# Cross-attention and feed-forward kernel: first tokens normalised in the key stage, value products set between key products

**Profile.** One profiled execution on the slowest core, in us unless ns is written; L12 is line 12 of the kernel. 1 busy time (PEld: TensorE's weight loads), 2 busy tenths in 40 slices (PEclk: granted clock), 3 DMA queues, 4 the chain that ended last, 5 costly groups with the idle time before them and its releaser, 6 DMA issues.

```text
span 2066.2 us, 25963 instructions
## 1 busy us (share of the span) xinstructions
PE 1793.3 (87%) x7070; PEld 937.9 (45%) x7071; DVE 1262.2 (61%) x2693; ACT 825.8 (40%) x1550; POOL 720.5 (35%) x656
## 2 busy tenths in 40 slices
PE   5599999999976579999998689999999986599997
PEld 3245445554543434444444345445554445444443
DVE  5757676776552889999996545544555334634343
ACT  3054455445543855445453323343333443211110
POOL 2154355435544026666667131212212014411111
PEclk8789999999997579999999889999999997599999
DMA  5110110100001289000001000000000006422220
GB/s 162 41 29 16 37 30 14 31 17 10 7 10 40 75 308 371 2 0 0 0 0 41 6 0 1 1 0 1 1 1 0 1 1 273 152 79 73 83 83 28
DMA packets 57215, 104.56 MB, mean 51 GB/s; under 512 B 14382, under 2 KB 18478, under 8 KB 55216
## 3 DMA queue, kind: packets, MB, share of 16 engines
q1 hardware_dynamic: 51456, 86.75, 12.8%
q0 software_dynamic: 5680, 16.85, 2.1%
HBM read 51.60 MB, written 53.82 MB: 51 GB/s over the span
## 4 chain that ended last, share of the span: by engine, by line
PE 64%; DVE 12%; issue 11%; POOL 6%; ACT 5%; DMA 0%; DVEq 0%; ACTq 0%; POOLq 0%; SPq 0%
PE bank L541 10%; PE bank L1569 7%; PE bank L1585 4%; PE bank L1144 3%; DVE mtmp L880 3%; PE bank L629 3%; PE bank L621 3%; PE bank L588 3%; PE bank L625 2%; PE bank L655 2%; PE bank L656 2%; PE bank L665 2%; PE bank L1162 2%; PE bank L1128 2%; PE bank L558 2%
## 5 line engine op out<-in xcount | busy, mean ns | idle before, releaser
L541 PE MATMUL bank<-xnT,wq 128*128 128x512 f32 x512 | 250.3, 624 | 4.3 <-DVE mtmp L880 1.5
L353 POOL TENSOR_TENSOR probs<-probs,mk_a 128x512 f32<-128x512 f32 x128 | 162.8, 1298 | 178.9 <-ACT probs L756 178.8
L541 PEld LDWEIGHTS bank<-xnT,wq 128*128 128x128 f32 x512 | 92.7, 195 | 124.0 <-issue 112.5
L1569 PE MATMUL bank<-w_in,mxT 128*128 x312 | 142.6, 600 | 2.2 <-DVE mxT L1635 2.2
L378 POOL TENSOR_TENSOR rcl<-rc,rch 128x256 fp32r<-128x256 f32 x32 | 23.3, 729 | 343.6 <-ACT rch L822 343.6
L621 PE MATMUL bank<-probs,va 128*32 128x512 f32 x512 | 126.8, 613 | 11.5 <-ACT probs L765 9.8
L758 ACT ACTIVATE probs<-bank 128x512 f32<-128x512 f32 x160 | 87.8, 597 | 115.2 <-PE bank L594 87.0
L856 DVE SCALAR_TENSOR_TENSOR ql<-bank,bq,qh 128x512 fp32r<-128x512 f32 x32 | 24.0, 751 | 175.9 <-ACT qh L741 174.9
L1302 DVE MATCH_REPLACE8 Wk<-m,Wk 128x512 f32<-128x512 f32 x192 | 128.3, 676 | 0.0
L756 ACT ACTIVATE probs<-bank 128x512 f32<-128x512 f32 x160 | 88.3, 596 | 92.9 <-PE bank L594 81.9
L625 PE MATMUL bank<-probs,one_a 128*32 128x512 f32 x512 | 125.0, 613 | 0.0
(11 more groups left out here) (253 smaller groups left out, 3925.6 us busy)
## 6 DMA issues: line engine op xcount, KB each, us to landing
sorted_tokens<-lb SPq DMA_DIRECT2D x3, 8514.0 KB, 48.5
x_res<-sorted_tokens SPq DMA_DIRECT2D x39, 258.0 KB, 2.7
sorted_tokens<-lb SPq DMA_DIRECT2D x1, 8772.0 KB, 57.7
x_res<-in_x SPq DMA_DIRECT2D x8, 1024.0 KB, 5.3
w_in<-in_w_in SPq DMA_DIRECT2D x8, 1024.0 KB, 15.1
w_down<-in_w_down SPq DMA_DIRECT2D x8, 512.0 KB, 15.7
mk_t<-in_mask SPq DMA_DIRECT2D x8, 308.0 KB, 3.0
wk<-in_wk SPq DMA_DIRECT2D x2, 1024.0 KB, 9.2
```

The lines of the kernel that those rows point to most:

```text
L353: pool.tensor_tensor(pr[:, u % 10, :], pr[:, u % 10, :], (mk_a if j < 4 else mk_b)[:], ALU.add)\
L541: mm = pe.matmul(qm(u)[:], wq[:, c, P * q:P * q + P], xnT[:, c, :], start=(c == 0), stop=(c == C - 1), skip_group_check=True)
L1569: mm = pe.matmul(bank[2 + j][:], txT[:, j, P * c:P * c + P], w_in_sb[:, bass.ds(e * (C * D) + c * D, D)], start=(c == 0), stop=(c == C - 1))
```

**Timings so far.**

| what | value |
|---|---|
| time, median of 3 (lowest to highest) | 2066.71 us (2065.72 to 2067.2) |
| profiled execution's own time | 2068.03 us |
| its span | 2066.2 us |
| busy share PE, DVE, ACT, POOL | 87%, 61%, 40%, 35% |
| chain that ended last: PE, DVE, issue, POOL, ACT | 64%, 12%, 11%, 6%, 5% |

**Reference program.**

```python
def _L0_xattn_ref(query_input, source_input, bias, wq, wk, wv, wo):
    q = jnp.einsum('bfd,dnh->bfnh', query_input, wq)
    k = jnp.einsum('btd,dnh->btnh', source_input, wk)
    v = jnp.einsum('btd,dnh->btnh', source_input, wv)
    q = q * HEAD_DIM ** (-0.5)
    logits = jnp.einsum('btnh,bfnh->bnft', k, q) + bias
    weights = jax.nn.softmax(logits, axis=-1)
    attn = jnp.einsum('bnft,btnh->bfnh', weights, v)
    return jnp.einsum('bfnh,nhd->bfd', attn, wo)
...
x = x + _L0_xattn_ref(_layernorm(x, axis=-1), ctx_1024, mask, wq, wk, wv, wo)
x = x + _L0_ffn_ref(_layernorm(x, axis=-1), ...)
x = x + _L1_xattn_ref(_layernorm(x, axis=-1), ctx_1024, ctx_1024, ...)
x = x + _L1_ffn_ref(_layernorm(x, axis=-1), ...)
```

**Patch.** In `load_kv` of layer 0 the tokens of group 0 are loaded before the value weights, and the value weights signal on a semaphore of their own (`wv_in`). Statistics, scale and normalising of group 0 move from `ahead` into the key and value stage of both layers: statistics ahead of VectorE's first key unit, scale at the end of GpSimd's setup, normalising after VectorE's first key unit. Products of the first value set of a batch come after its second key unit, those of the second set after its fourth; VectorE's copies follow the same order. A placeholder over `xn` keeps the key stage's buffers off it. The four padding memsets stay where they were.

```diff
+        work.enter_context(nc.sbuf_tensor("past_xn", [P, GT, D], F32))
         kf = work.enter_context(nc.sbuf_tensor("kf", [P, 2, KEYS], F32))
-        work.enter_context(nc.sbuf_tensor("beyond", [P, 11026], F32))
+        work.enter_context(nc.sbuf_tensor("beyond", [P, 8978], F32))
...
             cp.then_inc(sem("selected"), 1)
+            token_scale(pool, layer, 0)
             pool.sem_inc(sem("kv_over"), 1)
...
             def ahead(g, b):
-                rstd(g)
+                bias(g)
                 rstd(g + 1)
...
         def pe_kv(pe, layer):
             pe.wait_ge(sem("k_in"), (layer + 1) * 32)
             pe.wait_ge(sem("const"), 4)
-            for b in range(B):
-                for q in range(QUADS):
-                    u = b * QUADS + q
-                    pe.wait_ge(sem("kT_free"), layer * 8 + u + 1)
+            for u in range(B * QUADS):
+                b, q = u // QUADS, u % QUADS
+                pe.wait_ge(sem("kT_free"), layer * 8 + u + 1)
+                for c in range(C):
+                    mm = pe.matmul(bank[u % 2][:, 0:KEYS], wk[:, c, P * q:P * q + P], ctx_sb[:, b, c, :],
+                                   start=(c == 0), stop=(c == C - 1))
+                mm.then_inc(sem("kT_done"), 1)
+                if q == 1:
+                    pe.wait_ge(sem("wv_in"), (layer + 1) * 16)
+                    pe.wait_ge(sem("v_free"), layer * 4 + 2 * b + 2)
                     for c in range(C):
-                        mm = pe.matmul(bank[u % 2][:, 0:KEYS], wk[:, c, P * q:P * q + P], ctx_sb[:, b, c, :],
-                                       start=(c == 0), stop=(c == C - 1))
-                    mm.then_inc(sem("kT_done"), 1)
-            pe.wait_ge(sem("v_in"), (layer + 1) * 16 * (1 + 4 * C))
-            for b in range(B):
...
+                        mm = pe.matmul(bank[4][:], ctx_sb[:, b, c, 0:KA], wv[:, c, :], start=(c == 0),
+                                       stop=(c == C - 1))
+                    mm.then_inc(sem("v_done"), 1)
+                if q == 3:
+                    pe.wait_ge(sem("v_in"), (layer + 1) * 16 * 4 * C)
+                    for c in range(C):
+                        mm = pe.matmul(bank[5][:], ctx_b[:, b, c, :], wv[:, c, :], start=(c == 0), stop=(c == C - 1))
+                    mm.then_inc(sem("v_done"), 1)
...
         def dve_kv(dve, layer):
...
+            token_stats(dve, layer, 0)
             for u in range(B * QUADS):
                 U = layer * B * QUADS + u
+                b = u // QUADS
                 dve.wait_ge(sem("k_hi"), U + 1)
...
                 lo.then_inc(sem("k_split"), 1)
-            for b in range(B):
-                dve.wait_ge(sem("v_done"), layer * 4 + 2 * b + 1)
...
+                if u == 0:
+                    token_normalise(dve, layer, 0, False)
+                if u % QUADS == 1:
+                    dve.wait_ge(sem("v_done"), layer * 4 + 2 * b + 1)
...
+                if u % QUADS == 3:
+                    dve.wait_ge(sem("v_done"), layer * 4 + 2 * b + 2)
...
             def ahead(g, b):
-                stats(g)
-                normalise(g, False)
                 for q in range(QUADS):
...
                 sp.dma_start(wk[:], w[0].rearrange("(p c) n -> p c n", c=C)).then_inc(sem("k_in"), 16)
-                sp.dma_start(wv[:], w[1].rearrange("(p c) n -> p c n", c=C)).then_inc(sem("v_in"), 16)
+                if layer == 0:
+                    sp.dma_start(xr[:, 0:GT, :], x_tiles[:, 0:GT, :]).then_inc(sem("x_in"), 16)
+                sp.dma_start(wv[:], w[1].rearrange("(p c) n -> p c n", c=C)).then_inc(sem("wv_in"), 16)
...
             load_kv(0)
-            sp.dma_start(xr[:, 0:GT, :], x_tiles[:, 0:GT, :]).then_inc(sem("x_in"), 16)
             load_qo(0)
```

More of the change, by code:

```diff
@@ L330, in hold, with token_scale, bias @@
             eng.sem_inc(sem("held"), 1)
+        def token_scale(pool, layer, g):
+            G = layer * GROUPS + g
+            pool.wait_ge(sem("a_mv"), at(ATT, "a_mv", G, GT))
+            pool.tensor_tensor(ve[:], mv[:, :, 1], eps_c[:, 0:GT], ALU.add).then_inc(sem("a_ve"), 1)
+            pool.wait_ge(sem("a_ve"), at(ATT, "a_ve", G, 1))
+            pool.tensor_tensor(rs[:], ve[:], expo[:, 0:GT], ALU.pow).then_inc(sem("a_rs"), 1)
         def pool_att(pool, layer):
-            def rstd(g):
+            def bias(g):
                 G = layer * GROUPS + g
[L336 to L339, removed]
                 if layer == 1:
@@ L345, in rstd @@
                         .then_inc(sem("a_xb"), 1)
+            def rstd(g):
+                token_scale(pool, layer, g)
+                bias(g)
             def add_mask(g, q):
@@ L409, in pe_kv @@
             pe.wait_ge(sem("const"), 4)
-            for b in range(B):
-                for q in range(QUADS):
-                    u = b * QUADS + q
-                    pe.wait_ge(sem("kT_free"), layer * 8 + u + 1)
-                    for c in range(C):
-                        mm = pe.matmul(bank[u % 2][:, 0:KEYS], wk[:, c, P * q:P * q + P], ctx_sb[:, b, c, :],
-                                       start=(c == 0), stop=(c == C - 1))
-                    mm.then_inc(sem("kT_done"), 1)
-            pe.wait_ge(sem("v_in"), (layer + 1) * 16 * (1 + 4 * C))
-            for b in range(B):
[L420 to L426, removed]
+            for u in range(B * QUADS):
[8 more added lines that the diff above has]
+                    pe.wait_ge(sem("v_free"), layer * 4 + 2 * b + 2)
+                    for c in range(C):
+                        mm = pe.matmul(bank[4][:], ctx_sb[:, b, c, 0:KA], wv[:, c, :], start=(c == 0),
[6 more added lines that the diff above has]
+                    mm.then_inc(sem("v_done"), 1)
             pe.sem_inc(sem("kv_over"), 1)
@@ L447, in act_kv, with token_stats, token_normalise @@
             act.sem_inc(sem("kv_over"), 1)
+        def token_stats(dve, layer, g):
+            if layer == 0:
+                dve.wait_ge(sem("x_in"), 16 * g + 16)
+            G = layer * GROUPS + g
+            for t in range(GT):
+                dve.bn_stats(bn[:, t, :], tile_of(xr, g, t)).then_inc(sem("a_bn"), 1)
+            for t in range(GT):
+                hold(dve, "a_bn", at(ATT, "a_bn", G, t + 1))
+                dve.bn_aggr(mv[:, t, :], bn[:, t, :]).then_inc(sem("a_mv"), 1)
+        def token_normalise(dve, layer, g, after=True):
+            G = layer * GROUPS + g
+            hold(dve, "a_rs", at(ATT, "a_rs", G, 1))
+            for t in range(GT):
+                if after:
+                    hold(dve, "a_tp", at(ATT, "a_tp", G - 1, t + 1))
+                dve.tensor_scalar(xn[:, t, :], tile_of(xr, g, t), mv[:, t, 0:1], rs[:, t:t + 1],
+                                  ALU.subtract, ALU.mult).then_inc(sem("a_xn"), 1)
         def dve_kv(dve, layer):
@@ L468, in dve_kv @@
                 lo.then_inc(sem("k_split"), 1)
-            for b in range(B):
-                dve.wait_ge(sem("v_done"), layer * 4 + 2 * b + 1)
[L471 to L479, removed]
+                if u == 0:
+                    token_normalise(dve, layer, 0, False)
+                if u % QUADS == 1:
+                    dve.wait_ge(sem("v_done"), layer * 4 + 2 * b + 1)
                     if layer == 0:
-                        cp = dve.tensor_copy(dst, src)
+                        dve.tensor_copy(va[:, b, :], bank[4][:]).then_inc(sem("v_free"), 1)
                     else:
-                        cp = dve.tensor_tensor(dst, src, bv[rows, :].rearrange("p (q n) -> p q n", q=QUADS)
-                                               [:, :, KB * j:KB * j + KB], ALU.add)
-                cp.then_inc(sem("v_free"), 1)
+                        dve.tensor_tensor(va[:, b, :], bank[4][:], bv[:], ALU.add).then_inc(sem("v_free"), 1)
+                if u % QUADS == 3:
+                    dve.wait_ge(sem("v_done"), layer * 4 + 2 * b + 2)
+                    for j in range(4):
+                        rows = slice(KB * j, KB * j + KB)
+                        dst = vb[rows, b, :, KB * j:KB * j + KB]
+                        src = bank[5][rows, :].rearrange("p (q n) -> p q n", q=QUADS)[:, :, KB * j:KB * j + KB]
+                        if layer == 0:
+                            cp = dve.tensor_copy(dst, src)
+                        else:
+                            cp = dve.tensor_tensor(dst, src, bv[rows, :].rearrange("p (q n) -> p q n", q=QUADS)
+                                                   [:, :, KB * j:KB * j + KB], ALU.add)
+                    cp.then_inc(sem("v_free"), 1)
             dve.wait_ge(sem("v_free"), 2 + 4 * (layer + 1))
@@ L833, in stats, with normalise @@
             def stats(g):
[L834 to L850, removed]
+                token_stats(dve, layer, g)
+            def normalise(g):
+                token_normalise(dve, layer, g)
             def low_queries(g, q):
```

**Forecast.** TensorE was taken to carry the kernel's end (64% of the chain of waits), with its idle layer heads on that chain. Savings of 7.3 us in layer 0 and 7.7 in layer 1, 15 us, gave 2052 us, between 2047 and 2058.

**Outcome.** Change in run time: -0.53%.

| what | before | after |
|---|---|---|
| time, median (lowest to highest) | 2067.18 us (2065.72 to 2068.03, 6 runs) | 2058.02 us (2051.44 to 2059.86, 6 runs) |
| ratio to before, 95% interval | | 0.9947 (0.9937 to 0.9957) |
| profiled execution: time, span | 2068.03 us, 2066.2 us | 2059.15 us, 2057.4 us |
| busy share PE, DVE, ACT, POOL | 87%, 61%, 40%, 35% | 87%, 61%, 40%, 35% |
| chain: PE, DVE, issue, POOL, ACT | 64%, 12%, 11%, 6%, 5% | 64%, 12%, 11%, 6%, 4% |

What follows compares the result with a forecast made beforehand.

Steps and rivals of the forecast that it cites:

- the early normalising: Head of both layers: statistics, scale and normalising move under the key products, saving 5.1 us in layer 0, 5.2 in layer 1.
- the value products between the keys: Key and value stage: value products no longer all follow the keys, saving 2.2 us in layer 0, about 2.5 in layer 1.
- largely absorbed: Key pipeline: 4.4 us of moved work delay the second unit's split by roughly 2 us, which two buffers largely absorb.
- the estimated 13: Layer 0: value weights, landing near 9.9 us before, come an estimated 3 us later; products counted from 13 us.
- The last copies of layer 0: End of layer 0's key and value stage: last key split and copies of 1.19 us end near 37.6 instead of 39.85.
- a possible gain for the transposes: Head of the layers: the shorter idle stretch may spare some slow-clock transposes; nothing added for it.
- The way to a slower end that the forecast named: TensorE's key and value products at nearly double time for 25 us in one layer: about 2073 us; slower 0.03.

**Why the prediction named the right direction and 6 us too much.**

The forecast was 2052 us, with 2047 to 2058 as its range; 2058.02 was measured, at the upper edge, and 2055.69 when the same kernel was run again. The cause of the gain was named rightly: at the head of both layers TensorE stood idle, and its first transposes now start 6.2 us earlier in each (43.42 against 49.62 us in layer 0; 38.12 against 44.36 after the layer's first key product in layer 1).

**What carried it was the other half.** The forecast gave about 10 us of its 15 to the early normalising and 5 to the value products between the keys. With only the value products put between the key products the kernel took 2061.36 us, 5.8 less than before (five runs in two groups, at 2055 to 2056 and at 2061 to 2062 us); with only the tokens of group 0 loaded and normalised early it took 2063.82, 3.4 less. The main cause of the gain is that value products fill the time in which TensorE had waited for ScalarE's and VectorE's key splitting, instead of following all keys: alone they start the padding memsets (VectorE's clearing of rows, the last work of the key and value stage) 4.43 us earlier in layer 0 and 5.65 in layer 1, where the forecast had 2.2 and 2.5.

**The step that failed first** is that the early normalising's delay of VectorE's second key unit (one quad of heads: four products, then splitting) would be "largely absorbed" by the two buffers of the key pipeline. The delay itself was sized about right: forecast at roughly 2 us, it was 1.17 us in layer 0 and 3.02 in layer 1 with only the early tokens. But 0.75 and 2.51 us of it were left at the last key unit, and the memsets started 1.55 us later in layer 0, where a lower clock of TensorE added to it, and 2.52 in layer 1. In the whole change, where copies of the first batch's values stand behind those splits and the second batch's products wait for them, the memsets started at 38.52 us in layer 0 and 33.26 us after the first key product in layer 1, against 35.69 and 29.05 with only the value products put between the key products: 2.8 and 4.2 us of the 4.6 and 4.8 that the normalising saves behind the memsets came back ahead of them. Most of that in layer 1 hangs on one wait: with the second batch's value products in banks of their own, its memsets started after 28.37 us, and the kernel took 2050.15 us. Of these 7.9 us less than with the whole change, earlier memsets account for 5.6 (4.89 in layer 1, 0.67 in layer 0).

**The terms that looked right.** The change's net effect on the memsets, which the forecast put down to the interleaving, was 1.6 and 1.4 us where 2.2 and 2.5 stood in the sum, and the normalising saved 4.6 and 4.8 us behind them where 5.1 and 5.2 stood; together 12.4 us instead of 15. That the sum came near is partly luck, since an undersized gain met an undersized cost. The value weights landed 12.87 us into the span (issued at 2.27, 10.6 on the way), as the estimated 13; but the set of eight instructions behind them took 5.38 us instead of 3.60. In the second trace of the same kernel it took 5.40, at a granted clock of 0.68; in the first the clock reads 1.00 there, so that only the like duration points to the lower clock. The last copies of layer 0 ended at 38.25 us, where the forecast had 37.6: that left 1.1 us for the last key split besides the copies, and the split took 1.58.

**The clock was left out of the sum.** The forecast noted a possible gain for the transposes and added nothing. In the traced execution the stretch from the first transposes to the first query eviction took 8.25 us instead of 10.35 in layer 0, which gave about 2 us, and 10.80 instead of 8.10 in layer 1, which took 2.7 (granted clock 0.56 instead of 0.80); the gate stage, with 58.7 instead of 55.5 us, took 3.2, of which 0.6 came back behind it. With dummy products, whose results nothing reads, in the idle time over the memsets that first stretch needed 7.21 us in both layers, and its transposes 2.4 us instead of 3.6 to 3.9: the idle time does cost clock. How much isn't fixed by the change: in the seven traces without dummy products, that of the kernel before among them, the stretch took 7.98 to 8.36 us in seven cases and 10.04 to 10.83 in the other seven. So the 2 us and the 2.7 us are luck of the traced executions, as far as these runs show. The way to a slower end that the forecast named, value products at nearly double time, did occur, for single sets (5.38 and 5.37 us instead of 3.60) and not for all 25 us of key and value products.

**What stays open** is which stretches fall to the lower clock in a given execution. The gate stage took 58.7 us in one trace of the changed kernel and 55.6 in another, so its loss can't be put down to the change; the changed kernel's runs spread from 2051.4 to 2063.3 us, those of before only from 2065.5 to 2069.1, and why the earlier kernel spread less wasn't found.

**What to carry to other kernels.**

Before work is moved into the idle time of an engine, look at who waits for that engine two steps later: short idle pieces in a chain of splits and copies aren't free time if a buffer's release hangs on the end of it. Where products are interleaved, give each batch its own output bank if banks stand unused, so that TensorE waits for no copy. And price a product that starts behind an idle TensorE at both clock levels, and compare two kernels stage by stage: a stage that neither touches differed here by 3.2 us, a third of what the change is worth.

**What the runs showed of the hardware.**

TensorE's products of one kind came in different durations: a query product of eight instructions took 3.70 us at a granted clock of 1.00, 5.24 at 0.70 and 6.16 at 0.59, where most of it fell to the lower level (1.2 instead of 2.4 GHz). The 16 transposes of a group took 2.4 us (1.20 and 1.21) where other products had ended 0.99 us before, 3.6 to 3.9 us after 7.7 us of idle or more. Behind 3.38 us of idle in layer 1 the next value set took 5.37 us, and 6.65 in another execution; behind 1.38 us it took 3.70. The idle time alone doesn't tell: behind only 1.18 us at the head of layer 0, after TensorE's first 4.47 us of products, a set took 5.38. Unexpected was how much of a 0.5% difference this decides: the gate stage, which the change doesn't touch, took 55.5 or 58.7 us. The Trainium skill, "TensorE: Matmul & The Clock Gate", section "What's actually happening", says that the window over which TensorE's activity is judged is free-running and "doesn't reset when your kernel starts"; the two traces of the changed kernel, with the same product at 6.16 and 3.70 us in the stretch behind an idle time of 7.85 us in both, are in line with that, though they don't show the window itself.
